# A graph layer and an expert layer on one core: the matrix loaded as whole pieces in two slots in place of half pieces in four

### Which function is being tuned?

```python
# graph layer
h = item_feat @ W_item.T + b_item
b = layernorm(x) @ W_user.T + b_user
x = x + relu(adj @ h + b)
# expert layer: 8 experts, the best 2 for each row
xt = layernorm(x)
probs = softmax(xt @ Wr + br)
top_p, top_idx = top_k(probs, 2)
weights = top_p / top_p.sum(axis=-1, keepdims=True)
xe = layernorm(xt)[None] * ln_g[:, None] + ln_b[:, None]
hh = gelu(einsum('end,edh->enh', xe, W1) + b1[:, None])
y = einsum('enh,ehd->end', hh, W2) + b2[:, None]
out = x + sum over the row's 2 experts of weights * y
```

### Which lines change?

Each load now brings a whole piece for a group of 32 partitions, 832 KB, into two neighbouring half slots, which count as one slot; there are 2 such slots, and 2 semaphores in place of 4. A load waits until both halves of the piece two before have been turned. VectorE waits once for a whole piece and then turns its halves with two instructions as before. The first row block's first piece comes in 4 transfers in place of 8, two issued at once and two between ScalarE's copies of the features.

```diff
+    WN = NAT // 2
-        nat_loaded = [sem(f"nat_loaded{s}") for s in range(NAT)]
+        nat_loaded = [sem(f"nat_loaded{s}") for s in range(WN)]
         def load_adj(eng, k, i, ranges):
             rows = k.rows(adj)
-            for s, n, _, a, b in halves(k, i):
-                if i == 0 and not k.fixed:
-                    wait_alone(eng, adj_turned, k.c * (2 * PIECES) + (n - NAT))
-                else:
-                    after(eng, adj_turned, k.c * (2 * PIECES) + (n - NAT))
-                for g in ranges:
-                    eng.dma_start(nat[g * BLK:(g + 1) * BLK, s, 0:b - a, :],
-                                  rows[a * BLK:b * BLK, g * GI + i * J:g * GI + (i + 1) * J]
-                                  .rearrange("(r a) j -> a r j", a=BLK)).then_inc(nat_loaded[s], 16)
+            n, w = 2 * i + 2, i % WN
+            if i == 0 and not k.fixed:
+                wait_alone(eng, adj_turned, k.c * (2 * PIECES) + (n - NAT))
+            else:
+                after(eng, adj_turned, k.c * (2 * PIECES) + (n - NAT))
+            for g in ranges:
+                eng.dma_start(nat[g * BLK:(g + 1) * BLK, 2 * w:2 * w + 2, :, :].rearrange("a s r j -> a (s r) j")[:, 0:k.n // BLK, :],
+                              rows[:, g * GI + i * J:g * GI + (i + 1) * J]
+                              .rearrange("(r a) j -> a r j", a=BLK)).then_inc(nat_loaded[w], 16)
...
-            load_first(act, first_parts[0:3])
+            load_first(act, (0, 1))
...
-                if q % 2 == 1 and q < 10:
-                    load_first(act, first_parts[3 + q // 2:4 + q // 2])
+                if q in (3, 7):
+                    load_first(act, (2 + q // 4,))
...
                         after(dve, piece_used, k.c * PIECES + (i - TS + 1))
+                        dve.wait_ge(nat_loaded[i % WN], (k.c * (PIECES // WN) + i // WN + 1) * (16 * NG))
                         for s, n, loads, a, b in halves(k, i):
-                            dve.wait_ge(nat_loaded[s], (k.c * (2 * PIECES // NAT) + loads) * (16 * NG))
                             ...
```

More of the change, by code:

```diff
@@ L403, in load_adj @@
             rows = k.rows(adj)
-            for s, n, _, a, b in halves(k, i):
-                if i == 0 and not k.fixed:
-                    wait_alone(eng, adj_turned, k.c * (2 * PIECES) + (n - NAT))
-                else:
-                    after(eng, adj_turned, k.c * (2 * PIECES) + (n - NAT))
-                for g in ranges:
-                    eng.dma_start(nat[g * BLK:(g + 1) * BLK, s, 0:b - a, :],
-                                  rows[a * BLK:b * BLK, g * GI + i * J:g * GI + (i + 1) * J]
-                                  .rearrange("(r a) j -> a r j", a=BLK)).then_inc(nat_loaded[s], 16)
+            n, w = 2 * i + 2, i % WN
[7 more added lines that the diff above has]
+                              .rearrange("(r a) j -> a r j", a=BLK)).then_inc(nat_loaded[w], 16)
         def load_first(eng, parts):
             rows = adj[0:U, :]
[L417 to L420, removed]
+            for g in parts:
+                eng.dma_start(nat[g * BLK:(g + 1) * BLK, 0:2, :, :].rearrange("a s r j -> a (s r) j"),
+                              rows[:, g * GI:g * GI + J]
+                              .rearrange("(r a) j -> a r j", a=BLK)).then_inc(nat_loaded[0], 16)
         def load_features(eng, ranges, parts):
@@ L632, in _ @@
         def _(act):
-            first_parts = [(s, g) for s in range(2) for g in range(NG)]
-            load_first(act, first_parts[0:3])
+            load_first(act, (0, 1))
             act.wait_ge(wT_psum, 2)
@@ L1071, in _ @@
                         dve.wait_ge(nat_loaded[0], 16 * NG)
-                        dve.wait_ge(nat_loaded[1], 16 * NG)
                     ins = dve.transpose(adjT[:, 0, j, :], nat[:, 0:2, :, :].rearrange("p s r j -> p (s r) j")
```

### What did one profiled run look like?

One profiled execution on the slowest core, in us unless ns is written; L12 is line 12 of the kernel. 1 busy time (PEld: TensorE's weight loads), 2 busy tenths in 40 slices (PEclk: granted clock), 3 DMA queues, 4 the chain that ended last, 5 costly groups with the idle time before them and its releaser, 6 DMA issues.

```text
span 1781.1 us, 23491 instructions
## 1 busy us (share of the span) xinstructions
PE 1666.5 (94%) x6214; PEld 1051.7 (59%) x6214; DVE 1468.0 (82%) x2214; ACT 603.1 (34%) x556; POOL 1262.9 (71%) x1131
## 2 busy tenths in 40 slices
PE   5999999999999999999999999999999888999970
PEld 5555555555555555555555555555557666888750
DVE  2878898998898798999999999999987775777655
ACT  2322222222222222222222222222222766888760
POOL 0576668778778678678678678678667687888670
PEclk8999999999999999999999999999999998999995
DMA  9999999999999999999999999999966679777648
GB/s 210 317 336 325 314 331 304 362 331 299 361 329 306 343 311 330 346 335 341 341 335 341 332 340 336 332 336 339 340 213 189 193 260 277 237 245 244 218 154 351
DMA packets 367387, 538.14 MB, mean 302 GB/s; under 512 B 38664, under 2 KB 342368, under 8 KB 366560
## 3 DMA queue, kind: packets, MB, share of 16 engines
q1 hardware_dynamic: 226592, 304.41, 57.1%
q10 hardware_dynamic: 129664, 210.27, 36.3%
q0 software_dynamic: 11072, 22.76, 3.6%
HBM read 493.51 MB, written 43.83 MB: 302 GB/s over the span
## 4 chain that ended last, share of the span: by engine, by line
PE 67%; DVE 10%; DMA 9%; issue 7%; POOL 3%; ACT 2%; SPq 2%; another core or an unknown queue 0%; ACTq 0%; DVEq 0%; POOLq 0%
PE bank L940 34%; PE bank L953 6%; PE bank L948 6%; PE bank L950 6%; PE bank L1025 6%; PE bank L1039 5%; DMA nat<-in_adj 5%; DVE adjT L1107 4%; DVE xn L1095 2%; PE bank L436 2%; DMA y_far<-y_slots 2%; POOL adj_rest L790 1%; DMA y_slots<-spare,place_now 1%; PE bank L442 1%; PE bank L978 1%
## 5 line engine op out<-in xcount | busy, mean ns | idle before, releaser
L1107 DVE STREAM_TRANSPOSE adjT<-nat 128x3328 f32<-128x3328 f32 x238 | 836.4, 3549 | 114.5 <-PE bank L953 83.5
L790 POOL TENSOR_TENSOR adj_rest<-adjT,adj_high 128x512 fp32r<-128x512 f32 (+1 forms) x600 | 733.3, 1255 | 231.7 <-ACT adj_high L681 231.7
L940 PE MATMUL bank<-adjT,h_rows 128*128 128x512 f32 (+1 forms) x1920 | 834.1, 587 | 5.8 <-DVE h_rows L1078 3.0
L940 PEld LDWEIGHTS bank<-adjT,h_rows 128*128 128x128 f32 x1920 | 360.0, 191 | 421.0 <-issue 406.8
L681 ACT ACTIVATE adj_high<-adjT 128x2560 fp32r<-128x2560 f32 (+1 forms) x120 | 274.9, 2291 | 796.4 <-PE bank L953 587.6
L853 POOL DMA_INDIRECT y_slots<-spare,place_now x188 | 237.9, 1265 | 67.6 <-issue 56.2
L948 PE MATMUL bank<-adj_high,h_high 128*128 128x512 f32 (+1 forms) x600 | 278.7, 464 | 0.0
L953 PE MATMUL bank<-adj_rest,h_high 128*128 128x512 f32 (+1 forms) x600 | 234.1, 390 | 3.9 <-POOL adj_rest L790 2.7
L950 PE MATMUL bank<-adj_high,h_rest 128*128 128x512 f32 (+1 forms) x600 | 231.4, 386 | 0.0
L799 POOL DMA_INDIRECT expert_regions<-rows,dest x158 | 165.8, 1049 | 54.8 <-issue 39.5
L1025 PE MATMUL bank<-x_hi,w1s 128*128 128x512 f32 x376 | 133.6, 417 | 10.2 <-DVE x_lo L1339 5.8
(11 more groups left out here) (163 smaller groups left out, 1361.8 us busy)
## 6 DMA issues: line engine op xcount, KB each, us to landing
nat<-in_adj ACTq DMA_DIRECT2D x468, 416.0 KB
nat<-in_adj SPq DMA_DIRECT2D x468, 416.0 KB
w1s<-split_weights SPq DMA_DIRECT2D x47, 516.0 KB
w2s<-split_weights SPq DMA_DIRECT2D x47, 516.0 KB
xs<-expert_regions SPq DMA_DIRECT2D x47, 260.0 KB
y_near<-y_slots SPq DMA_DIRECT2D x3, 1792.0 KB, 10.0
xin<-in_x SPq DMA_DIRECT2D x19, 256.0 KB, 10.4
x_kept<-x SPq DMA_DIRECT2D x19, 256.0 KB
```

What stands on the lines that cost most here:

```text
L790: pool.tensor_tensor(adj_rest[:, i % TS, WHOLE + j, 0:k.n], adjT[:, i % TS, WHOLE + j, 0:k.n], adj_high[:, j, 0:k.n].bitcast(F32), ALU.sub ...
L940: pe.matmul(acc[k.s][:, 0:k.n], h_rows[:, i * KP + j, :], adjT[:, i % TS, j, 0:k.n], start=(i == 0 and j == 0), stop=False)
L1107: dve.transpose(adjT[:, i % TS, :, a * BLK:b * BLK].rearrange("p k (r a) -> p r k a", a=BLK), nat[:, s, 0:b - a, :].rearrange("p r (k j) - ...
```

### How long did it take before?

| what | value |
|---|---|
| median of 3 runs | 1779.44 us (1774.99 to 1818.72) |
| the profiled execution's own time | 1782.9 us |
| its span | 1781.1 us |
| mean granted TensorE clock | 0.974 |
| busy TensorE / VectorE / GpSimd / ScalarE | 94% / 82% / 71% / 34% |
| DMA | 538.14 MB, mean 302 GB/s |
| matrix loads | 468 of 416 KB on each of two queues |
| chain of waits | TensorE 67%, VectorE 10%, DMA 9% (`nat` loads 5%) |

### What was expected?

The prediction took TensorE to set the pace in the matrix stage, with DMA and VectorE close behind. No gain, and about 1.2 us lost in each of 20 row blocks, +24 us, gave 1,803 us, range 1,768 to 1,865.

### What happened to the run time?

Slower: a run takes 0.52% more time than it did.

The kernel after takes 1788.99 us (median of 42 runs, 1779.2 to 1802.89), the kernel before 1788.21 us (42 runs, 1771.45 to 1831.8). The ratio is 1.0052, with an interval of 1.0033 to 1.0071: 0.5% slower, about 9 us.

A forecast was written before the change was run, and what follows sets the result against it.

The forecast's parts named there:

- within 2%: Whole kernel: the case that the time stays within 2% of the kernel before, given a chance of 0.53.
- Nothing is gained, and the margin goes: Matrix stage: a row block still takes 65 to 67 us, and losing the cover for slow stretches costs 24 us.
- the loop of issue, load and transpose: Matrix loads, two slots: 7.2 + 2 + 10.1 = 19.3 us for two pieces, 65 to 67 us a row block with VectorE's gaps.
- the 1.2 us for each row block: Matrix stage: loss from slow stretches once the margin is gone, over 20 row blocks, +24 us.
- Issuing half as many transfers saves nothing: Issue of matrix loads: fewer transfers bring no gain, since ScalarE and the queues wait anyway.
- 2 us from issue to the first bytes: Each matrix load: an estimated 2 us between its issue and its first bytes.
- 10.1 us at the mean 337 GB/s: Each matrix load: time to bring one 3.4 MB piece, against 8.7 us at the best slices' 390 GB/s.
- the slow stretches of 214 to 250 GB/s beside the stores: Matrix stage, beside the stores of the weights: slow loading that the lost margin had covered, about 1.2 us per row block.
- microsecond or two: Start of the kernel: the changed first loads move it by a microsecond or two.
- The rival, that fewer transfers in flight leave the matrix a steadier 390 GB/s,: Matrix stage: few DMA waits and TensorE's short gaps go, ending at 1,765 us; no chance of its own given.

### Why was the prediction right in direction and range, and missed the size?

The prediction was 1,803 us, 24 us more than the 1779.44 us of before, with "within 2%" as the likeliest case. The ratio measured was 1.0052 (1.0033 to 1.0071), about 9 us more.

**Main cause.** The cost comes from the prefetch depth: a slot is free only when both halves of its piece are turned, so the first half's load leaves one transpose later, and the first transpose waits for the whole piece. With the later issue alone on the kernel before the time rose 0.75% (1.0045 to 1.0105). With VectorE's wait for both halves added it was 1.24% (1.0057 to 1.0191). With all of the change except the size of the transfers, the new order of the first loads among it, it was 1.61% (1.0120 to 1.0202). With whole transfers as well, the kernel after, 0.52% is left. The table has the traced execution of each, between 320 and 1300 us:

| kernel | ratio | traced run, us | VectorE's waits for the matrix, us | TensorE busy of 980 us |
|---|---|---|---|---|
| before | 1 | 1782.9 | 13.9 | 974.06 |
| before, new order of the first loads | 1.0002 | 1793.97 | 2.3 | 977.66 |
| after | 1.0052 | 1787.14 | 16.3 | 974.88 |
| before, later issue | 1.0075 | 1807.98 | 28.0 | 965.08 |
| the same, VectorE waits for both halves | 1.0124 | 1806.27 | 46.8 | 958.30 |
| after, old order of the first loads | 1.0128 | 1793.10 | 38.6 | 963.00 |
| after, half transfers | 1.0161 | 1809.81 | 37.4 | 965.27 |

In the last four kernels of the table VectorE waits 14 to 33 us more for the matrix than in the kernel before, and TensorE is busy 9 to 16 us less. The kernel after itself differs from the kernel before by 2.4 us and 0.8 us there, which is too little to tell in one execution.

**"Nothing is gained, and the margin goes": right, and the size in part luck.** The prediction reckoned that the loop of issue, load and transpose uses up the 67 us of a row block, and put 24 us on what slow stretches then cost; the 1.2 us for each row block in it was not worked out from anything. The kernel with the new slots but half transfers costs 1.61%, about 29 us. That the margin is thin is shown by a longer delay: with SyncE's loads held back until the first half of the next piece was turned, some 6 us, the kernel took 2376.25 us, and VectorE waited 413.6 us for the matrix between 320 and 1300 us. A part of that may be TensorE's granted clock, 0.888 against 0.974 over the execution. In the kernel after both queues are empty from 811 to 813 us (7 GB/s), where the kernel before moves 353 GB/s.

**"Issuing half as many transfers saves nothing": this step failed, for the kernel as it was built.** It is the term that was missing from the sum. The kernel after is 1.1% below the same kernel with half transfers, about 19 us (0.0109 x 1780), and its matrix stage ended 18.4 us earlier. That roughly fills the gap between the 24 us predicted and the 9 measured. But it holds with the new order of the first loads only: with the old order, half and whole transfers took 1.0124 and 1.0128.

Why the transfers' number counts is argued and not shown. The prediction's reason was that ScalarE and the queues wait anyway. Four transfers took ScalarE 2.00 us to issue and two 0.92 us, after the transpose that frees the slot, and `adj_high` on ScalarE then began 2.10 us after the first issue in place of 1.06. TensorE's matmuls waited 2.3 us for `adj_rest`, GpSimd's part of the same split, between 320 and 1300 us with half transfers and 0.3 us with whole ones, and 6.6 us against none for a transpose. On the way of the load itself the microsecond may well be hidden: a half transfer's 416 KB take 2.0 us at the 213 GB/s of one queue alone (an estimate), longer than the 0.5 us until the next one is issued.

The Trainium skill, DMA: Bandwidth & Descriptors, section Issuing engines are not separate DMA queues, calls a sequencer's time to initiate a DMA usually small relative to the DMA itself. The trace agrees on its size: 0.5 us for each of these transfers, of which a half one moves for 2 us by that estimate and a whole one for 4.

**"2 us from issue to the first bytes": right where the queues are idle, short where one is at work.** After ScalarE's issue at 812.0 us in the kernel after, with both queues empty, its bytes flow from 814 us on. After its issue at 309.1 us, while SyncE's queue was moving its half, they began at 312.5 us, after 3.4 us. In the run with SyncE's loads held back it was 6 us once (issued at 485.9, moving from 492). Whether the other queue's work is what delays them was not tried.

**The load at "10.1 us at the mean 337 GB/s": right as a mean, wrong as a picture.** It is the mean of faster and slower stretches. In the kernel after the matrix came at 380 GB/s from 304 to 308 us, while both queues had transfers, and at 213 GB/s in the next 4 us, while SyncE's was alone. The piece that VectorE then waited 2.37 us for is the one that SyncE's queue finished alone, and where the queues took turns throughout, with SyncE's loads held back, every piece was late. With the weights' splitting left out after the first expert, the kernel before had none of its 13.9 us of waits for the matrix; that takes away loads and stores in SyncE's queue between its matrix loads, and work of ScalarE and GpSimd with them. But it had 2.3 us with the splitting in place and the new order of the first loads, so this is no proof. The prediction saw the slow stretches of 214 to 250 GB/s beside the stores and put the loss there, without the two queues as the reason.

**Where in the kernel the 9 us lie: only in part shown.** At the start the second piece's transposes began at 62.8 us in place of 57.8, of which 1.1 us reached the end of the first row block, as the prediction's "microsecond or two". With the splitting left out of both kernels the medians are 5.5 us apart (1774.61 and 1780.12 us) and the matrix stages end 5.3 us apart, but the ratios to the kernel before are equal within their intervals (0.9955 and 0.9958). The single profiled executions of before and after end the matrix stage 1.8 us apart, the other way. The expert stage, untouched, took 401 to 420 us in the profiled executions of all these kernels, so a single trace hides 9 us.

**Left open.** The kernel after with the old start (the first two pieces in half transfers at their old places) took 1.28% more than before (1.0078 to 1.0179), 0.76% more than with the new start, though the new start alone moved the kernel before by nothing (1.0002, 0.9959 to 1.0044). Its loop code is that of the kernel after, yet VectorE waited 38.6 us for the matrix in the loop against 16.3. How the start sets the way in which the two queues meet 300 us later was not found, and so the steps above do not add up in every order.

**The rival, that fewer transfers in flight leave the matrix a steadier 390 GB/s,** did not come: the mean was 336 and 334 GB/s in the two stretches, against 324 and 337, and the time rose.

### What carries over to other kernels?

With the same bytes of buffer, halving the number of slots takes away the early half of the next load; look at how long before its use each load lands, and try one more wait as a dose, which here turned a 0.5% change into 33% and so showed that little was left. The number of transfers can count too when loads are issued at the moment a slot comes free: half as many were worth 1.1% here with one order of the first loads and nothing with another, so a part of such a change is best timed in more than one surrounding. A busy share of the DMA engines near 1 does not say that they run at full rate: read the GB/s beside it, and which queues had work.

### What did the runs show of the hardware?

One queue that moved the matrix alone, a transfer of 32 partitions after another with 1,664 bytes in a row, ran at 213 GB/s, two such queues together at 380 GB/s. It is not a bound of a queue as such: at the kernel's end SyncE's queue alone brings `y_far`, on 128 partitions and with 176 of 224 packets over 8 KB, at 423 GB/s. These are the queues of the kernel after from 1748 to 1754 us:

```profile
DMA packets 224, 2.54 MB, mean 423 GB/s; under 512 B 32, under 2 KB 48, under 8 KB 48
...
q1 hardware_dynamic: 224, 2.54, 99.6%
```

Whether the 32 partitions or the short rows hold the single queue at 213 GB/s was not tried. The Trainium skill, DMA: Bandwidth & Descriptors, section Rules for kernel authors, says that spreading transfers over the issuing engines doesn't help bandwidth, since they share the same 16 DMA engines. For this form the traces say otherwise: two queues at work together moved 380 GB/s and one alone 213, and the measurement decides.
